# Two rebuilt stages of a convolution-attention-experts kernel: the first attention and the experts

## The diff under test

The first attention: the value weights become a load of their own, and the later loads are issued by SyncE once the two small ones have landed. Warm-up products go from 14 to 11. Values of both groups use two banks of group 1, so the scores of group 0 need no values and come ahead of group 1's projections. The averages of four images run as one batch. The inverse sums are widened by GpSimd instead of ScalarE, and spread into banks 2 and 1 of group 0. VectorE copies all four turned images of group 0, where ScalarE had one. Six more products on zeros stand between the two norm gathers.

The experts: the out-projection is accumulated in the experts' own bank instead of a bank that ScalarE copies and GpSimd adds to the tokens; its bias is added in the last step. Token copies use banks 1 and 3 in another order, the gates are spread for all four images at once with banks of either group, and all experts of a group wait once for all its gated tokens.

```diff
-WARM = 14
+WARM = 11
...
-        Q0_BANK, K0_BANK, V0_BANK = 2, 3, 1
-        TURNED0_ON_DVE = [3, 2]
-        PV0_BANK, SPREAD0_BANK = 0, 1
+        Q0_BANK, K0_BANK = 2, 3
+        V0_BANK = [1, 0]
+        TURNED0_ON_DVE = [4, 2]
+        PV0_BANK = 0
+        SPREAD0_BANK = [2, 1]
...
-        LOGIT_BANK, GATE_T_BANK, EXPERT_BANK = 2, 3, 0
-        SPREAD_BANK = [2, 3, 1, 1]
-        COPY_BANK = [1, 0]
+        LOGIT_BANK, GATE_T_BANK, EXPERT_BANK = 2, 2, 0
+        SPREAD_AT = [[(0, 1), (0, 2), (0, 3), (1, 1)], [(1, 2), (1, 3), (0, 1), (1, 1)]]
+        COPY_BANK = [1, 3]
...
-            for part in ("second", "fifth", "fourth"):
+            sp.wait_ge(loaded["first"], 16)
+            sp.wait_ge(loaded["values"], 16)
+            for part in ("second", "third", "fifth", "fourth"):
                 sp.dma_start(packed[part][:], packs[part]).then_inc(loaded[part], 16)
...
-            def residual1(g):
-                pool.wait_ge(projected_ready, g + 1)
-                pool.tensor_tensor(tok[1][g][:], projected[g][:], tok[0][g][:], ALU.add).then_inc(tok_ready[1], 1)
+            def widen0(g):
+                pool.wait_ge(inv0_ready, g + 1)
+                pool.tensor_copy(inv0_wide[g][:], inv0[g][:].unsqueeze(3).broadcast_to([P, HALVES, GB, C]))\
+                    .then_inc(inv0_wide_ready, 1)
...
             def scores0(g):
                 pe.wait_ge(q0_ready, g + 1)
                 pe.wait_ge(k0_ready, g + 1)
-                pe.wait_ge(v0_ready, g + 1)
+                if g == 1:
+                    pe.wait_ge(v0_ready, GROUPS)
...
-            def average0(g, first):
-                for b in range(first, first + 2):
-                    turned0_by(g, b)
+            def average0(g):
+                pe.wait_ge(turned0_dve[g], TURNED0_ON_DVE[g])
+                if TURNED0_ON_DVE[g] < GB:
+                    pe.wait_ge(turned0_act[g], GB - TURNED0_ON_DVE[g])
                 for to in range(HALVES):
-                    for b in range(first, first + 2):
+                    for b in range(GB):
                         last = mm(bank[g][b * C:(b + 1) * C, PV0_BANK, 0:T], v0[g][:, to, b * C:(b + 1) * C],
                                   prob0_t[g][:, b, to, :], start=(to == 0), stop=(to == HALVES - 1))
...
             def project_out(g):
                 pe.wait_ge(attn1_ready, g + 1)
-                mm(bank[g][:, PROJ_BANK, 0:T], w_proj, attn1[g][:], start=True, stop=True).then_inc(proj_done, 1)
+                pe.wait_ge(ln_ready[1], g + 1)
+                mm(bank[g][:, EXPERT_BANK, 0:T], w_proj, attn1[g][:], start=True, stop=False)
...
+            def spread_gates(g):
                 pe.wait_ge(gate_t_ready, g + 1)
-                pe.wait_ge(copied_ready[g], 2)
+                for other in range(GROUPS):
+                    pe.wait_ge(copied_ready[other], 2)
                 if g == 0:
                     pe.wait_ge(loaded["fifth"], 16)
-                spread_gate(g, 3, 0)
-                spread_gate(g, 0, 0)
-                spread_gate(g, 3, 1).then_inc(spread3_done, 1)
-                spread_gate(g, 0, 1).then_inc(spread_done[g], 1)
-                spread_gate(g, 1, 0)
-                spread_gate(g, 1, 1).then_inc(spread_done[g], 1)
-
-            def spread_gates2(g):
-                pe.wait_ge(spread3_ready, g + 1)
-                spread_gate(g, 2, 0)
-                spread_gate(g, 2, 1).then_inc(spread_done[g], 1)
+                else:
+                    pe.wait_ge(spread3_ready, 1)
+                    pe.wait_ge(gated_ready[0], CHUNKS)
+                for k in range(CHUNKS):
+                    for b in (3, 0, 1, 2):
+                        spread_b = spread_gate(g, b, k)
+                        if k == CHUNKS - 1:
+                            spread_b.then_inc(spread3_done if b == 3 else spread_done[g], 1)
...
-            def experts(g, first):
+            def experts(g):
+                pe.wait_ge(gated3_ready, g + 1)
+                pe.wait_ge(gated_ready[g], 3 * CHUNKS)
                 for k in range(CHUNKS):
-                    for b in range(first, first + 2):
+                    for b in range(GB):
                         expert(g, b, k)
...
             project0(0)
             project_v0(0)
+            scores0(0)
             project0(1)
-            scores0(0)
             project_v0(1)
             scores0(1)
...
             turn0(1, 0)
-            average0(0, 0)
             turn0(1, 1)
             spread0(0)
             turn0(1, 2)
-            average0(0, 2)
+            average0(0)
             turn0(1, 3)
-            average0(1, 0)
             spread0(1)
-            average0(1, 2)
+            average0(1)
             prepare_center()
             norm_gather(0)
+            fill(1, 6)
             norm_gather(1)
...
             center_input(0)
-            project_out(0)
             ln_center1(0)
...
             route(0)
-            project_out(1)
+            project_out(0)
             route(1)
             copy(0, 0)
             copy(1, 0)
-            fill(0, 1)
+            project_out(1)
+            copy(0, 1)
             copy(1, 1)
-            copy(0, 1)
             turn_gates(0)
-            spread_gates301(0)
+            spread_gates(0)
             turn_gates(1)
             expert_bias(0)
-            spread_gates2(0)
-            spread_gates301(1)
-            spread_gates2(1)
+            spread_gates(1)
             expert_bias(1)
...
# ScalarE
-            softmax0(1, 0)
-            widen(0)
-            softmax0(1, 1)
-            turned0(0, 3)
-            softmax0(1, 2)
+            for b in range(GB):
+                softmax0(1, b)
             scale(0)
-            softmax0(1, 3)
-            widen(1)
...
-            projected1(0)
             ln_square(1, 1)
...
-            projected1(1)
+            copied_tokens(0, 0)
             second_share(0)
             copied_tokens(1, 0)
+            copied_tokens(0, 1)
             second_share(1)
-            copied_tokens(0, 1)
-            copied_tokens(0, 0)
             copied_tokens(1, 1)
...
# VectorE
-                v.tensor_tensor(result[g][:], bank[g][:, EXPERT_BANK, 0:T], tok[1][g][:], ALU.add)\
-                    .then_inc(result_ready, 1)
+                v.scalar_tensor_tensor(out=result[g][:], in0=bank[g][:, EXPERT_BANK, 0:T], scalar=b_proj,
+                                       in1=tok[g][:], op0=ALU.add, op1=ALU.add).then_inc(result_ready, 1)
...
             queries0(0)
             values0(0)
+            max0(0, 0)
             queries0(1)
-            max0(0, 0)
+            max0(0, 1)
             values0(1)
-            for b in range(1, GB):
-                max0(0, b)
+            max0(0, 2)
+            max0(0, 3)
...
             max0(1, 3)
+            turned0(0, 3)
             turned0(1, 0)
+            inverse0(1)
+            turned0(1, 1)
             mix_scale(0)
-            turned0(1, 1)
-            inverse0(1)
             mix_add(0)
             norm_stat(0)
+            norm_widen(0)
             mix_scale(1)
             mix_add(1)
-            norm_widen(0)
```

More of the change, by code:

```diff
@@ L53 @@
 LAYOUT = {
-    "first": {"wq0": P, "wk0": P, "wv0": P, "bq0": 1, "bk0": 1, "bv0": 1, "gamma": 1, "gn_w": 1, "gn_b": 1,
-              "b_proj": 1, "eps": 1},
+    "first": {"wq0": P, "wk0": P, "bq0": 1, "bk0": 1, "bv0": 1, "gamma": 1, "gn_w": 1, "gn_b": 1, "b_proj": 1,
+              "eps": 1},
+    "values": {"wv0": P},
     "second": {"ident": P, "ones": P, "gather4": P, "center": P, "mean32": P, "head_of_k": HEADS,
@@ L96, in const @@
             return packed[part][:, a:b]
-        wq0, wk0, wv0 = (const("first", n) for n in ("wq0", "wk0", "wv0"))
+        wq0, wk0 = (const("first", n) for n in ("wq0", "wk0"))
+        wv0 = const("values", "wv0")
         bq0, bk0, bv0, gamma, gn_w, gn_b, b_proj, eps = (
@@ L134, in build @@
         norm_neg_shift = per_group("norm_neg_shift", [P, 1])
-        tok = [per_group("tok0", [P, T]), per_group("tok1", [P, T])]
-        projected = per_group("projected", [P, T])
+        tok = per_group("tok", [P, T])
         ln_sq = [per_group(f"ln_sq{n}", [P, T]) for n in range(2)]
@@ L190, in build @@
             sem(n) for n in ("norm_wide_ready", "norm_gather_done", "norm_mv_ready", "norm_rstd_ready"))
-        projected_ready = sem("projected_ready")
-        tok_ready = [sem("tok0_ready"), sem("tok1_ready")]
+        tok_ready = sem("tok_ready")
         centered_done, sq_ready, var_done, rstd_ready, ln_ready = (
@@ L198, in build @@
                              "prob1_ready"))
-        center_proj_done, center_proj_ready, pv1_done, attn1_ready, proj_done = (sem(n) for n in (
-            "center_proj_done", "center_proj_ready", "pv1_done", "attn1_ready", "proj_done"))
+        center_proj_done, center_proj_ready, pv1_done, attn1_ready = (sem(n) for n in (
+            "center_proj_done", "center_proj_ready", "pv1_done", "attn1_ready"))
```

(111 more changed lines are left out.)

## The computation

```python
# first attention, per image over its 256 pixels, then group norm (8 groups of 4 channels)
q, k, v = proj(x, Wq, bq), proj(x, Wk, bk), proj(x, Wv, bv)
attn = softmax(einsum('bnc,bmc->bnm', q, k) / sqrt(32))
out = gamma * einsum('bnm,bmc->bnc', attn, v) + x
t = to_tokens(group_norm(out, gn_w, gn_b))
# second attention: windows of 16 tokens, 4 heads of 8, causal
qkv = layer_norm(t) @ w_qkv.T
t = t + window_attention(qkv) @ w_proj.T + b_proj
# experts: top 2 of 8, shares normalised over the two
u = layer_norm(t)
probs = softmax(u @ router_w + router_b)
top_p, top_i = top_k(probs, 2); top_p /= top_p.sum()
t = t + sum_k top_p[k] * (u @ expert_w[top_i[k]] + expert_b[top_i[k]])
```

## Where the time went without the edit

| what | value |
|---|---|
| median of 3 runs (lowest to highest) | 66.10 us (66.01 to 72.55) |
| the profiled execution's own time | 66.41 us |
| span of its profile | 64.6 us |
| TensorE busy | 51.4 us (79%) |
| VectorE busy | 37.6 us (58%) |
| ScalarE busy | 32.7 us (51%) |
| GpSimd busy | 9.7 us (15%) |
| chain that ended last | TensorE 54%, ScalarE 20%, VectorE 18%, issue 4% |

### One profiled run, no edit

The page is one execution under the profiler, slowest core; times in us unless marked ns, Lnnn a source line. Parts: engine busy times, 40 slices in busy tenths (PEclk is TensorE's granted clock), DMA queues, the critical chain, the costliest instruction groups (busy, mean ns, idle before and its releaser), DMA issues.

```text
span 64.6 us, 1520 instructions
## 1 busy us (share of the span) xinstructions
PE 51.4 (79%) x611; PEld 36.3 (56%) x611; DVE 37.6 (58%) x101; ACT 32.7 (51%) x91; POOL 9.7 (15%) x18
## 2 busy tenths in 40 slices
PE   3999987869986957967479993799999973978930
PEld 2678755635743545517269972688479833545500
DVE  0001669999247087416948999920079993469440
ACT  0702209999946406293980693954942466520000
POOL 3048990000000000000000000000006200167000
PEclk9999999999999999999999999999999999999999
DMA  0899500000000000000000000000000000000022
GB/s 0 197 374 397 192 0 0 0 0 0 10 0 0 0 0 0 0 0 0 5 0 10 5 10 0 0 10 0 0 0 0 0 0 0 0 0 0 10 81 81
DMA packets 1303, 2.23 MB, mean 35 GB/s; under 512 B 144, under 2 KB 912, under 8 KB 1296
## 3 DMA queue, kind: packets, MB, share of 16 engines
q1 hardware_dynamic: 1008, 1.30, 6.2%
q10 hardware_dynamic: 288, 0.84, 3.5%
HBM read 1.87 MB, written 0.26 MB: 33 GB/s over the span
## 4 chain that ended last, share of the span: by engine, by line
PE 54%; ACT 20%; DVE 18%; issue 4%; POOL 0%; DVEq 0%; ACTq 0%; POOLq 0%
ACT prob L625 7%; PE bank L354 6%; PE bank L492 5%; PE bank L486 5%; PE bank L294 5%; ACT q L680 4%; PE bank L522 3%; PE bank L337 3%; ACT copied L722 2%; PE bank L451 2%; PE bank L306 2%; DVE prob L919 2%; PE bank L307 2%; DVE shifted L906 2%; PE bank L434 2%
## 5 line engine op out<-in xcount | busy, mean ns | idle before, releaser
L625 ACT ACTIVATE prob<-bank,neg_max 128x256 f32<-128x256 f32 x16 | 7.5, 491 | 1.7 <-DVE neg_max L808 1.7
L263 POOL TENSOR_TENSOR tok<-projected,tok 128x256 f32<-128x256 f32 x2 | 1.4, 723 | 39.5 <-ACT projected L705 39.5
L337 PE MATMUL bank<-pack_second,prob 128*128 128x128 f32 x32 | 5.1, 286 | 0.8 <-ACT prob L625 0.8
L808 DVE TENSOR_REDUCE neg_max<-bank 128x2 f32<-128x512 f32 x8 | 5.2, 684 | 0.6 <-PE bank L324 0.6
L1019 DVE TENSOR_TENSOR gated<-bank,copied 128x512 f32<-128x512 f32 x6 | 3.9, 686 | 2.4 <-PE bank L492 2.3
L492 PE MATMUL bank<-gate_t,pack_fifth 32*128 32x256 f32 x32 | 3.6, 400 | 1.7 <-ACT gate_t L714 1.0
L337 PEld LDWEIGHTS bank<-pack_second,prob 128*128 128x128 f32 x32 | 3.3, 140 | 2.8 <-ACT prob L625 2.3
L799 DVE TENSOR_SCALAR q<-bank,pack_first 128x256 f32<-128x256 f32 x2 | 1.0, 483 | 6.7 <-PE bank L307 6.7
L354 PE MATMUL bank<-prob_t,v 128*32 128x256 f32 x32 | 4.2, 384 | 0.7 <-DVE prob_t L813 0.7
L294 PE MATMUL bank<-warm 128*128 128x256 bf16 x14 | 3.2, 419 | 1.1 <-POOL warm L246 1.1
L492 PEld LDWEIGHTS bank<-gate_t,pack_fifth 32*128 32x128 f32 x32 | 2.4, 184 | 2.7 <-ACT spread L718 1.4
(11 more groups left out here) (117 smaller groups left out, 112.8 us busy)
## 6 DMA issues: line engine op xcount, KB each, us to landing
pack_third<-in_pack_third ACTq DMA_DIRECT2D x1, 624.0 KB, 4.7
pack_second<-in_pack_second SPq DMA_DIRECT2D x1, 337.0 KB, 5.2
pack_fourth<-in_pack_fourth SPq DMA_DIRECT2D x1, 288.0 KB, 5.3
x_in<-in_x SPq DMA_DIRECT2D x2, 128.0 KB, 3.6
out_tokens<-result SPq DMA_DIRECT2D x2, 128.0 KB, 1.7
pack_first<-in_pack_first ACTq DMA_DIRECT2D x1, 196.0 KB, 3.3
pack_fifth<-in_pack_fifth SPq DMA_DIRECT2D x1, 128.0 KB, 5.1
```

The costliest lines, as they stand in the source:

```text
L337: last = nc.tensor.transpose(bank[g][:, b, col:col + P], prob0[g][:, half, b, to * P:(to + 1) * P], ident)
L625: act.activation(prob0[g][:, half, b, :], bank[g][:, b, half * T:(half + 1) * T], ACT.Exp, bias=neg_max0[g][:, half, b:b + 1], accum_out=s ...
L808: v.tensor_reduce(neg_max0[g][:, :, b], bank[g][:, b, :].rearrange("p (h t) -> p h t", h=HALVES), AX, ALU.max, negate=True).then_inc(max0_ ...
```

## Expected

The prediction took one chain through all engines as the bound: 66.1 - 3.0 (first attention) - 1.8 (last stage) = 61.3, plus a little for new waits, gives 61.6 us; range 60.2 to 63.8.

## Timing with the edit

Change in run time: -6.8%.

The kernel after took 61.64 us, the median of 4 runs (61.39 to 62.30), against 66.33 us for the kernel before, measured beside it (median of 4, 66.01 to 72.55 us); the ratio is 0.932 with a 95% interval of 0.922 to 0.943. The profiled execution took 62.30 us, its span is 60.1 us (64.6 before).

What follows compares the result with a forecast made beforehand.

Steps and rivals of the forecast that it cites:

- The two stages: The rebuilt first attention, forecast to gain 3.0 us, and the rebuilt last stage (experts), forecast to gain about 1.8 us.
- new waits on four copies at once: A little time allowed for new waits on four copies at once, moving the forecast from 61.3 to 61.6 us.
- late spread: Last stage: spreading four images at once removes the 1.13 us spread behind ScalarE's copy; group 1's gating replaces part.
- One chain through all engines: Whole kernel: no engine bounds it; the time is one chain through all of them.
- The early start: First attention: projections begin near 3.6 instead of 4.27 us, group 0's scores near 6.3 instead of 7.72; gains about 1.0.
- the held-back loads: Kernel start: only small loads in flight, with 11 of 14 warm-up products, lets projections begin near 3.6 us, not 4.27.
- ScalarE's relief and the batch: First attention: ScalarE loses two widenings and one turned copy; a four-image batch takes 1.11 us instead of twice 1.01.
- The out-projection: Last stage: the out-projection's 0.43 us leaves the path ahead of the second layer norm.
- The gates: Last stage: GpSimd's residual sum goes and the gate copy stops queuing, but TensorE's copies hold the gates; 0.5 us kept.
- Experts: Last stage: about 1.0 us per group; only group 1's half of 1.94 stays behind the last gating; 0.9 us more.
- The way to slower: Batches idle TensorE; its clock falls through norm and second attention, doubling some 7 us: 68 us; slower by over 2% 0.05.

## Afterwards

### Why the prediction was right, and where its steps were not

The time was forecast as 61.6 us and measured as 61.64 (61.39 to 62.30), beside 66.33 for the kernel before, which the forecast took as 66.1. That the two agree to 0.04 us is luck. The two stages were put at 3.0 and 1.8 us, with 0.3 us allowed for new waits on four copies at once; the traces of the two kernels give 2.6 and 1.9, so a first stage put too high was met by an allowance that no run shows to be needed. The 2.6 itself is one execution's: in three other runs with the same first stage (one of them with all loads issued at once) the second layer norm began 2.67, 2.85 and 3.32 us earlier than before.

The main causes are two knots that the rebuild cut. In the first attention, group 1's averages no longer stand behind work of group 0 and run as one batch of four images: of the 2.6 us, 1.92 lie between the start of group 0's second exponentials (those of image 1) and the end of group 1's averages (12.06 us before, 10.14 after; called the stretch below). Another 0.43 were there at its start, and 0.27 came behind it, up to the second gather of the group norm. With the averages done in pairs of images again the stretch grew by 1.0 us; with VectorE's former order, a copy and the inverse sums of group 1 behind the scaling of group 0, it grew by 1.16. In the last stage the spread of image 2's gates no longer waits until ScalarE has copied image 3's: with that late spread alone put back, the time from the first spread to the last expert went from 6.55 to 7.59 us, and before it was 7.60.

**What bounds the kernel.** One chain through all engines was named as the bound, and this held. The lead, by which the kernel after reaches a place earlier than the kernel before, was 2.62 us at the second gather of the group norm and still 2.61 at the second layer norm, with the whole second attention between. With the first attention rebuilt alone, the second norm began at 40.14 us (40.38 with both stages) and the tail then took 19.02 us, as before (19.04).

**The early start.** About 1.0 us was forecast up to the exponentials, with part of the cause in the held-back loads. Measured are 0.61 at the first exponential (9.54 to 8.93) and 0.43 at image 1's (10.54 to 10.11). This size is uncertain: in the six other traces, all with this front but one that issues all loads at once, image 1's exponentials began at 9.38 to 10.39 us, which is a gain of 0.15 to 1.16. The loads are the wrong step: with all loads issued at once the first projection still began at 3.63 us and the kernel took 61.75 us. What remains is smaller first loads (132 KB instead of 196 KB for the block that is waited for), fewer warm-up products and the scores' earlier place; those were not tried apart. Keys of group 1 did stand ahead of the first exponential on ScalarE, as forecast (they start at 8.55 us, the exponential at 8.93). Not in the forecast were the queries of group 1, which now pass VectorE ahead of image 1's maximum: they took 0.18 us of the gain back, and 0.17 to 0.18 in the other runs too.

**ScalarE's relief and the batch.** Both were named as causes, and both are real. With ScalarE's former work put back (both widenings of the inverse sums and one copy of a turned image) the stretch grew by 0.43 us, with the averages in pairs by 1.0; a batch of four images took 1.10 us, 1.11 forecast. Missing from the forecast was VectorE's order: with its former order the stretch grew by 1.16 us, more than for either cause that was named. So the forecast had about the right size for this part (2.0 us beside the early start, 1.92 measured) with one of its three causes left out, which is luck too. The averages ended at 20.25 us instead of 19.6, because the early start brought less in this execution.

**The out-projection.** Its 0.43 us were forecast to leave the path of the second layer norm. The lead grew from 2.61 to 3.07 us there, by 0.46. This is read from the two traces; the out-projection was not put back alone.

**The gates.** Half a microsecond was kept for the residual sum leaving GpSimd and for a gate copy that no longer queues. The lead grew by 0.41, from 3.07 to 3.48, but only the copy gave it. VectorE's selection step did become short (timeline of the kernel after):

```profile
46.51 0.23 DVE L939 SCALAR_TENSOR_TENSOR delta<-pick,delta 128x64 f32<-128x64 f32 x1
...
49.65 0.17 DVE L965 TENSOR_SCALAR den<-exp 128x8 f32<-128x8 f32 x1 [0.78 <-ACT exp L693]
49.76 0.23 DVE L990 TENSOR_TENSOR gate<-share 128x64 f32<-128x64 f32 x1
```

It took 0.65 us before and 0.23 after. Yet the last sum of group 0's gates went from 52.69 to 49.76, a lead of 2.93 us, less than the 3.07 that came in. VectorE sat idle for 0.78 us ahead of a step of group 1 that stands before that sum in its order; this step waits for an exponential, which ScalarE does only behind a token copy, and that copy waits for TensorE's products. Chain of the kernel after:

```profile
48.02 0.88 PE bank L487 x4
...
48.92 0.60 ACT copied L706
49.52 0.11 ACT exp L693
```

The time saved on VectorE turned into this wait; that TensorE's token copies would hold the gates was forecast. The gates' copy itself then starts at 50.52 us instead of 53.98, without three token copies ahead of it, which in the kernel before stood on the chain:

```profile
52.53 1.57 ACT copied L722 x3
```

In the kernel before, the two slow steps (0.56 and 0.65 us) lay beside GpSimd's sums of two f32 tiles, from 49.08 to 50.48 us, and took 0.22 and 0.23 without them. The Trainium skill, "SBUF — State Buffer", section "Who interferes with whom", says that VectorE and GpSimd share one port pair of the on-chip memory under an exclusive lock, and that a VectorE instruction with two inputs there contends with a GpSimd instruction that reads there. The trace agrees: both steps read two tiles, and they lost 0.34 and 0.42 us. With the first attention rebuilt alone, where GpSimd still does the sums (46.20 to 47.61 us), they took 0.56 and 0.65 us again.

**Experts.** About 0.9 us was forecast and 1.04 measured (the lead grew from 3.48 to 4.52). The named cause, the late spread, is shown by the run that put it back. That only group 1's experts then stay behind the last gating is also as forecast: 1.10 us of products on the chain after, 1.94 before, and 1.91 with the late spread back.

**The way to slower.** A clock that falls through the second attention did not come in the profiled execution of the kernel after: its granted clock is 1.00 from 0 to 54 us. It did come with the averages cut into pairs: in that trace the granted clock is 0.50 from about 39.4 to 46.2 us, and the first products of the second layer norm took 1.15 and 0.85 us instead of 0.63 and 0.43. So the fall does not need the batch. Whether the six added products on zeros keep it away was not tried.

### What to carry to other kernels

When two groups of work alternate on one engine, look for a step of the second group that stands in program order behind a step of the first that waits long; moving two small VectorE steps ahead of such a wait was worth 1.16 us here, as much as either rebuilt product (1.0 and 1.04). Narrow products of several blocks belong in one batch when all inputs are ready (four images in 1.10 us, two in 1.01), and a bank that must be emptied before the last block can be written puts a copy and a product (0.61 and 1.12 us) on the chain. Holding back later loads is not a gain by itself: here the 132 KB load that is waited for landed in 2.9 us with the hold and 2.7 without.

### What the runs showed of the hardware that was not expected

Programs with the same front differ at its end by up to a microsecond: image 1's exponentials began at 10.11 us in the kernel after, at 9.38 with only the late spread of gates put back and at 10.39 in that with VectorE's former order. The second pair of projections took 0.85 us on the chain of the kernel after (from 4.84 us) and 0.45 with the late spread (from 4.93 us). The durations are near two to one, as between the levels of 1.2 and 2.4 GHz, though the recorded granted clock reads 1.00 from 0 to 6 us in both. The Trainium skill, "TensorE: Matmul & The Clock Gate", section "What's actually happening", says that the activity window behind the clock runs freely and is not reset when a kernel starts, which is why the moment of the change varies. The two runs agree in that the same products become faster at different moments; the record of the clock doesn't show it. A difference below 1 us between two single executions of this kernel therefore says little unless both are read from the same later landmark.

In three of the traces TensorE stopped among the 128 narrow products of the second attention's averages for 1.2 to 2.0 us, with no wait that the profile names, always behind the 102nd. Stretches of the run with ScalarE's work put back (us, TensorE busy, weights, VectorE, ScalarE, GpSimd, granted clock, DMA share, GB/s):

```profile
40.00:41.00 1.00, 0.10 (x8) 0.00 (x0) 0.00 (x0) 0.00 (x0) 0.00 (x0) 1.00 0.00 0
41.00:42.00 1.00, 0.00 (x0) 0.00 (x0) 0.00 (x0) 0.00 (x0) 0.00 (x0) 1.00 0.00 0
42.00:44.00 2.00, 1.87 (x31) 1.60 (x32) 0.00 (x0) 0.38 (x1) 0.00 (x0) 0.78 0.04 8
44.00:46.00 2.00, 2.00 (x7) 1.50 (x5) 0.00 (x0) 0.72 (x2) 0.00 (x0) 0.50 0.00 0
```

Here TensorE is idle from 40.10 to 42.13 us, and about 1 us later, when it is busy again, the granted clock falls to 0.50, the level of 1.2 GHz. With the averages in pairs the order was the other way round: the clock was at 0.50 from about 39.4 us, and TensorE stopped from 40.76 to 41.98. In the run with VectorE's former order the stop was 1.44 us long and the clock stayed at 1.00. So neither can be taken as the cause of the other. What TensorE waits for there stays open, and so does whether the kernel after is freer of it (none of its four executions was over 62.30 us) or was lucky.
